# A three-layer feature-interaction tower on one core: form 0 of the left factor by DMA and ScalarE copy instead of selection matmuls

**Trace summary.** How to read it: one execution, slowest core, us unless ns; L and a number is a source line. 1 busy time by engine, 2 the same in 40 slices (tenths; PEclk the granted TensorE clock), 3 DMA queues, 4 the chain that set the end, 5 groups by cost and what they waited for, 6 DMA issues and landing times. The chain is left out here.

```text
span 359.9 us, 3518 instructions
## 1 busy us (share of the span) xinstructions
PE 302.6 (84%) x1320; PEld 100.7 (28%) x1320; DVE 270.3 (75%) x152; ACT 60.0 (17%) x111; POOL 257.8 (72%) x191
## 2 busy tenths in 40 slices
PE   0000749949999999999999999999999999998996
PEld 0000213312333332323332333333333332333426
DVE  0011289279999899999999999999999799577001
ACT  1011012022100310031012201220122040103111
POOL 5777779749889887988797889888459299436000
PEclk9999978978999999999999999999999999999998
DMA  6448579378543964494369237924961120200000
GB/s 221 73 153 252 169 183 387 57 136 325 205 78 49 319 243 77 120 386 116 66 216 381 27 72 231 362 24 86 331 246 14 46 65 0 58 0 2 0 0 0
DMA packets 50773, 51.99 MB, mean 144 GB/s; under 512 B 37474, under 2 KB 40036, under 8 KB 46532
## 3 DMA queue, kind: packets, MB, share of 16 engines
q1 hardware_dynamic: 40340, 39.92, 33.5%
q10 hardware_dynamic: 6320, 10.79, 11.3%
q0 software_dynamic: 4096, 1.06, 3.0%
HBM read 41.26 MB, written 2.10 MB: 120 GB/s over the span
## 5 line engine op out<-in xcount | busy, mean ns | idle before, releaser
L493 DVE TENSOR_TENSOR z_vector<-left,r_forms 128x2048 f32<-128x2048 f32 (+1 forms) x122 | 255.8, 2156 | 58.3 <-DMA r_forms<-x_rows 30.5
L543 PE MATMUL result<-z_vector,w_sb 128*64 128x512 f32 x920 | 210.9, 610 | 51.8 <-DVE z_vector L493 50.2
L304 POOL TENSOR_TENSOR z_pool<-r_forms,xj_forms 128x1024 f32<-128x1024 f32 x58 | 135.8, 2374 | 32.0 <-PE result L543 18.0
L288 POOL DMA_INDIRECT gathered_rows<-table,row_index x128 | 121.4, 948 | 37.4 <-issue 35.1
L543 PEld LDWEIGHTS result<-z_vector,w_sb 128*64 128x64 f32 x920 | 67.0, 141 | 189.9 <-issue 171.4
L543 PE MATMUL result<-z_pool,w_sb 128*64 128x512 f32 x232 | 53.5, 599 | 0.4 <-POOL z_pool L304 0.4
L361 ACT ACTIVATE x_sb<-result 128x512 f32<-128x512 f32 x24 | 14.3, 598 | 169.9 <-PE result L543 169.9
L472 DVE TENSOR_REDUCE d_sums<-x_sb 128x32 f32<-128x512 f32 x24 | 16.0, 673 | 19.7 <-ACT x_sb L361 19.7
L543 PEld LDWEIGHTS result<-z_pool,w_sb 128*64 128x64 f32 x232 | 15.3, 136 | 36.2 <-issue 34.6
L346 ACT ACTIVATE left<-xj_forms 128x512 f32<-128x512 f32 x32 | 18.1, 595 | 19.2 <-issue 7.6
L337 ACT ACTIVATE left<-h_form 128x512 f32<-128x512 f32 x16 | 9.6, 602 | 62.1 <-DVE z_vector L493 39.3
(11 more groups left out here) (32 smaller groups left out, 28.8 us busy)
## 6 DMA issues: line engine op xcount, KB each, us to landing
r_forms<-x_rows SPq DMA_DIRECT2D x32, 1024.0 KB, 9.8
xj_forms<-x_sb ACTq DMA_DIRECT2D x32, 256.0 KB, 5.1
h_form<-x_rows SPq DMA_DIRECT2D x16, 256.0 KB, 3.1
gathered_rows<-table,row_index POOLq DMA_INDIRECT x128, 3.3
x_rows<-gathered_rows SPq DMA_DIRECT2D x32, 64.0 KB, 2.5
w_sb<-w ACTq DMA_DIRECT2D x1, 1024.0 KB, 5.5
w_top_sb<-w_top ACTq DMA_DIRECT2D x1, 512.0 KB, 6.6
w_top_sb<-w_top ACTq DMA_DIRECT2D x1, 256.0 KB, 5.4
```

What stands on the lines that cost most here:

```text
L288: nc.gpsimd.indirect_dma_start(gathered_rows[:, half % GATHERED, g], None, table, bass.IndirectOffsetOnAxis(ap=row_index[:, at:at + 1], ax ...
L304: nc.gpsimd.tensor_tensor(z_pool[:, unit % NZP, t], forms[:, t, s0:s1], xj1_forms[form_buffer(n, p)][:, t].unsqueeze(1).broadcast_to([128, ...
L493: nc.vector.tensor_tensor(z_vector[:, unit % NV, t, 0:s1 - s0], left[:, t, bank].unsqueeze(1).broadcast_to([128, s1 - s0, C]), forms[:, t, ...
L543: done = nc.tensor.matmul(result[n][K * t:K * t + K], weights, z[:, t], start=first, stop=last)
```

**Timings so far.**

| what | value |
|---|---|
| median of 3 runs | 361.54 us |
| the profiled execution: its time, its span | 361.73 us, 359.9 us |
| busy: PE, DVE, POOL, ACT | 302.6, 270.3, 257.8, 60.0 us |
| L577, the selection matmuls: records, mean of one | 64 (16 stages, each two matmuls of two passes), 641 ns |
| DVE products waiting for L577 | 27.7 us, 5 times |
| ScalarE copies of bank 1 from xj_forms, from h_form | 32 and 16, 595 and 602 ns each |
| xj_forms<-x_sb transfers, two a stage | 32 of 256 KB, median 5.1 us from issue to landing |
| r_forms<-x_rows transfers | 32 of 1024 KB, median 9.8 us |
| GpSimd products and row gathers | 135.8 and 121.4 us busy |

**Reference program.**

```python
# B, M, D = 512, 32, 16; every width is 64
e = jnp.stack([tbl_f[ids[:, f]] for f in range(32)], axis=1)      # 512 x 32 x 16
x0 = xk = e
for W in (W0, W1, W2):                                            # 32 x 32 x 64, then 32 x 64 x 64
    xk = relu(jnp.einsum('bmd,bhd,mhk->bkd', x0, xk, W))
    outs.append(jnp.sum(xk, axis=2))
h = jnp.concatenate([*outs, dense_ctx], axis=1)                   # 512 x 208
h = jnp.maximum(h @ W_top1 + b_top1, 0.0)                         # 512 wide
h = jnp.maximum(h @ W_top2 + b_top2, 0.0)                         # 256 wide
y = h @ W_top3
```

**Modification.** TensorE's selection matmuls are gone, and the selection matrix with them. In their place ScalarE issues two DMAs a stage that read rows 0 to 31 of x_sb and write each to four partitions of a new tile xj0_form (one buffer for both layers), and then copies xj0_form into `left[:, t, 0]`, one copy for each half. VectorE waits for the copy of its own half. The new copies and DMAs stand at fixed places in ScalarE's program. The scratch space of the software DMA queue is halved, which makes room for the tile.

```diff
+        xj0_form = sb("xj0_form", [128, 2, C])
...
+            def copy_xj0(n, p):
+                at = LAYER_AT[n, p]
+                for t in range(2):
+                    act.wait_ge(xj0_loaded[t], 16 * (at + 1))
+                    if at > 0:
+
+                        act.wait_ge(z_vector_ready, 2 * VECTOR_BEFORE[LAYERS[at - 1]] + 3 + t)
+                    nc.scalar.activation(left[:, t, 0, 0:C], xj0_form[:, t, 0:C], ACT.Copy
+                                         ).then_inc(left0_copied, 1)
...
-                        act.wait_ge(selected, LAYER_AT[n + 1, p - 1] + 1)
                         for t in range(2):
+                            act.wait_ge(xj0_loaded[t], 16 * (LAYER_AT[n + 1, p - 1] + 1))
...
+            def load_xj0(n, p):
+
+                act.wait_ge(x_ready[n - 1], p + 1)
+                if LAYER_AT[n, p] > 0:
+                    act.wait_ge(left0_copied, 2 * LAYER_AT[n, p])
+                for t in range(2):
+                    rows = x_sb[n - 1][K * t:K * t + H, 0:C]
+                    act.dma_start(xj0_form[:, t, 0:C], rows.unsqueeze(1).broadcast_to([H, DELTAS, C])
+                                  ).then_inc(xj0_loaded[t], 16)
...
             copy_h(0)
             relu(0, 0)
+            load_xj0(1, 0)
             load_xj1(1, 0)
+            copy_xj0(1, 0)
             for p in range(NP - 1):
+                if p > 0:
+                    load_xj0(2, p - 1)
                 copy_xj1(1, p)
+                if p > 0:
+                    copy_xj0(2, p - 1)
                 copy_h(p + 1)
                 relu(1, p)
                 if p > 0:
                     copy_xj1(2, p - 1)
                 relu(0, p + 1)
+                load_xj0(1, p + 1)
                 load_xj1(1, p + 1)
+                copy_xj0(1, p + 1)
                 if p > 0:
                     relu(2, p - 1)
                 load_xj1(2, p)
 
             last = NP - 1
+            load_xj0(2, last - 1)
             copy_xj1(1, last)
+            copy_xj0(2, last - 1)
...
             copy_xj1(2, last - 1)
             relu(1, last)
+            load_xj0(2, last)
             load_xj1(2, last)
             act.wait_ge(top_loaded, 16 * 7)
             for k in range(N1):
                 early(k)
+            copy_xj0(2, last)
             copy_xj1(2, last)
...
-                        dve.wait_ge(selected, LAYER_AT[n, p] + 1)
+                        dve.wait_ge(left0_copied, 2 * LAYER_AT[n, p] + t + 1)
...
-            def select(n, p):
-
-                pe.wait_ge(x_ready[n - 1], p + 1)
-                if LAYER_AT[n, p] > 0:
-                    pe.wait_ge(z_vector_ready, 2 * (VECTOR_BEFORE[LAYERS[LAYER_AT[n, p] - 1]] + 2))
-                for t in range(2):
-                    done = nc.tensor.matmul(left[:, t, 0], select_sb[K * t:K * t + K],
-                                            x_sb[n - 1][K * t:K * t + K], start=True, stop=True)
-                done.then_inc(selected, 1)
...
-            select(1, 0)
             pe.wait_ge(w12_loaded, 16)
             for p in range(NP - 1):
-                layer(1, p, {1: [lambda: select(2, p - 1)]} if p > 0 else {})
+                layer(1, p)
                 vector_unit(0, p + 1, 0)
                 squares(p + 1)
                 if p > 0:
-                    layer(2, p - 1, {1: [lambda: select(1, p + 1)]})
-                else:
-                    select(1, 1)
+                    layer(2, p - 1)
             last = NP - 1
-            layer(1, last, {1: [lambda: select(2, last - 1)]})
+            layer(1, last)
             early(0)
-            layer(2, last - 1, {0: [lambda: early(1)], 1: [lambda: select(2, last), lambda: early(2)],
-                                "pool": [lambda: early(3)]})
+            layer(2, last - 1, {0: [lambda: early(1)], 1: [lambda: early(2)], "pool": [lambda: early(3)]})
             layer(2, last, {0: [lambda: early(N1)], 1: [lambda: early(N1 + 1)], "pool": [lambda: early(N1 + N2)]})
...
-    nc = bacc.Bacc("TRN2", target_bir_lowering=False, num_devices=1, dynamic_dma_scratch_size=8192)
+    nc = bacc.Bacc("TRN2", target_bir_lowering=False, num_devices=1, dynamic_dma_scratch_size=4096)
```

More of the change, by code:

```diff
@@ L110, in pool_after, with build @@
     return POOL_BEFORE[stage] + len(pool_units(*stage))
-def build(nc, table, ids, base, w0, w0_mirror, not_twice, w12, select, dense, w_top1, b_top1, w_top2, b_top2, w_top3,
+def build(nc, table, ids, base, w0, w0_mirror, not_twice, w12, dense, w_top1, b_top1, w_top2, b_top2, w_top3,
           out):
@@ L138, in build @@
         w12_sb = sb("w12_sb", [128, 2, 2, 8, K])
-        select_sb = sb("select_sb", [128, 128])
         x_sb = [sb(f"x{n + 1}_sb", [128, C]) for n in range(3)]
@@ L175, in build @@
         w12_loaded = sem("w12_loaded")
-        select_loaded = sem("select_loaded")
         top_loaded = sem("top_loaded")
@@ L185, in build @@
         xj1_loaded = [[sem(f"xj1_loaded{k}_t{t}") for t in range(2)] for k in range(2)]
-        selected = sem("selected")
+        xj0_loaded = [sem(f"xj0_loaded_t{t}") for t in range(2)]
+        left0_copied = sem("left0_copied")
         left_copied = sem("left_copied")
@@ L408, in _ @@
             act.dma_start(fold_mask[:], not_twice).then_inc(w0_loaded, 16)
-            act.dma_start(select_sb[:], select).then_inc(select_loaded, 16)
             act.dma_start(w12_sb[:], w12).then_inc(w12_loaded, 16)
@@ L622, in _ @@
             squares(0)
-            pe.wait_ge(select_loaded, 16)
-            select(1, 0)
             pe.wait_ge(w12_loaded, 16)
             for p in range(NP - 1):
-                layer(1, p, {1: [lambda: select(2, p - 1)]} if p > 0 else {})
+                layer(1, p)
                 vector_unit(0, p + 1, 0)
@@ L690 @@
                     for w in (a["L0_rec_W1"], a["L0_rec_W2"])], axis=1)
-    select = np.tile((np.arange(K)[:, None] == h).astype(np.float32), (2, 1))
     dense = a["dense_ctx"].reshape(NP, 2, TB, D).transpose(3, 1, 0, 2).reshape(D, 2, NP * TB)
@@ L695 @@
         "w0": np.concatenate([plain, squares], axis=1), "w0_mirror": mirror, "not_twice": not_twice,
-        "w12": w12, "select": select, "dense": dense,
+        "w12": w12, "dense": dense,
         "w_top1": a["W_top1"], "b_top1": a["b_top1"].reshape(N1, 128).T,
```

**Effect.** Run time went up by 8.5%.

The changed kernel takes 394.18 us (median of 10 runs, 390.35 to 400.03) against 362.45 us before (10 runs in the same comparison): 1.085 times the time, 95% interval 1.081 to 1.090. The profiled execution took 393.46 us with a span of 391.6 us, 31.7 us more than the 359.9 us of before.

The account below looks back on a forecast made before the run. The prediction took VectorE to bound the laps and TensorE only the last stages. It summed 361.5 + 25 (laps) + 5 to 8 (start) - 3 (saved matmuls) to about 390 us, 388 with some absorption, range 372 to 400.

Parts of the forecast that it names:

- The mechanism that it named for the main loss: In five laps, ScalarE's wait for layer 2's form 0 delays h_form's copy and VectorE by 5 us each: 25 us.
- the gain from the saved matmuls: On TensorE, 16 selection slots of 1.1 us go; only the last four or so count, giving back about 3 us.
- What bounds the kernel: VectorE multiplies without pause from about 105 to 282 us, its delays paid in full; TensorE limits from about 260 us.
- The transfer needs about 10.6 us: In the laps, beside big r_forms loads, the new transfer issued at about 188 us lands at 198 to 199 us.
- The start: Layer 1's first two selections: landing and copy replace a slot, some 4 us each, about 8 us, part perhaps absorbed.
- Small transfers that land within 5 us and hold nothing up: Rival in the laps: h_form isn't delayed, ending about 360 or 356 us; chances 0.07 within 1%, 0.08 faster.
- More bytes on the DMA engines in the laps: Rival set for the follow-up swap: added 8 MB slow r_forms loads, 388 us or more whatever the order; no chance given.
- A slower TensorE: Rival set for the follow-up swap: missing matmuls let TensorE's clock drop, lengthening laps, 388 us or more; no chance given.

**Why the prediction was right.**

The forecast was 388 us, slower, within 372 to 400; measured were 394.18 us against 362.45 us before. The mechanism that it named for the main loss is the one the runs show; one of its smaller terms, the gain from the saved matmuls, had the wrong sign. The main cause is the order on ScalarE. In each lap its wait for the transfer of form 0 of layer 2 stands ahead of the copy of the next pair's h_form, which VectorE needs at once. With only these two swapped, all transfers and copies kept, the kernel took 369.71 us instead of 394.18 us: 24.5 of the 31.7 us. And in the kernel before, with the transfers added but unused, one such wait in each lap in front of h_form's copy raised the time from 372.62 to 392.08 us, with the selection matmuls still in place.

Point by point:

- What bounds the kernel: VectorE through the laps. This held. Its busy time stayed at 270.3 us and its idle time before the products rose from 58.3 to 96.4 us; a pause of VectorE in a lap was paid in full: the swap took 23.7 us of pauses away (26.1 less 2.4) and 24.5 us off the time. What the forecast left out: before the change VectorE did pause, 2.0 us at 123 to 128 us for r_forms, where the forecast had it without a pause, and 2.4 us at 281 to 284 us for a selection. In the changed kernel both pauses fell away, so the 26.1 us of new ones cost 21.6 us net.
- The transfer needs about 10.6 us beside the large loads of r_forms, as xj_forms did before. In the five laps it took 10.0, 13.7, 11.2, 11.7 and 11.6 us (medians of two). VectorE was to pause 5 us in each of five laps; it paused 4.4, 6.9, 4.8, 4.6 and 4.5 us, 25.3 us in place of the 25 forecast, and 0.8 us in a sixth lap.
- The start was to cost 5 to 8 us with nothing to hide the transfer. VectorE began stage (1,1) 8.9 us later than before, and giving the first two stages back to the selection matmuls, with h_form copied first, took 6.35 us off the time (369.71 to 363.36 us). The landing in place of a matmul was sized well: some 4 us each time were forecast, 3.6 and 4.6 us measured from the ReLU to VectorE's product. What the sum left out is that the new transfers can push back those of xj_forms behind them on ScalarE's queue, and with them GpSimd's products and the gather that follows. The kernel before with unused transfers at the same places took 10 us longer, 372.62 against 362.29 us; in the one trace of it, of an execution of 368.33 us, VectorE was 7.9 us late, all of it by 138 us. In a trace of the same transfers with the extra wait this lag at the start did not appear, so its size isn't settled.
- The saved matmuls were to give back 3 us. This is the step that missed: between the end of the laps and the end of the kernel nothing came back and 1.2 us more were lost. Before its last stage VectorE waited 12.8 us for the last copy of form 0, which stands behind four ReLUs of the early top layer on ScalarE, where a selection matmul had been waited for 6.5 us. With h_form first, selections at the start and this copy moved ahead of the ReLUs, the kernel took 359.25 us against 361.46 us, and 363.36 us without that last move. So the place of that one copy cost about 4 us, and the saved matmuls are worth about 2 us, which the changed kernel's order hid.
- The forecast added 26.5 us to 361.5; measured were 31.7 us on 362.45. Against its terms the start came to 8.9 us instead of 5 to 8, the laps to 21.6 net instead of 25, and the end to 1.2 us lost instead of 3 gained. Two misses of 3 to 4 us, in the laps and at the end, had opposite signs, so that part of the closeness of 388 to 394 is luck.

The rival explanations fell for the main loss. Small transfers that land within 5 us and hold nothing up: in the laps they took 10.0 to 13.7 us. More bytes on the DMA engines in the laps: the swap kept them all and took 24.5 us off, and with the unused transfers VectorE ran from 138 to 289 us without a pause, 7.9 us late at both ends. A slower TensorE: its mean granted clock fell from 0.976 to 0.948 in the changed kernel, but in the profiled executions with the extra wait and all matmuls it was 0.965 at 391.08 us, and with h_form first 0.963 at 369.58 us; the clock doesn't explain these 21.5 us.

**What to carry to other kernels.**

When a matmul that prepares an operand is replaced by a transfer and a copy, the price isn't the copy's 0.6 us but the place of its wait in the copying engine's program: every instruction behind it inherits what is left of the landing time, which was 10 to 14 us in a lap here. Put copies that are wanted soon ahead of the wait for a transfer that is wanted later; here that order alone was worth 24.5 us. The Trainium skill ("DMA: Bandwidth & Descriptors", Rules for kernel authors) advises to issue a DMA early, compute, and wait on its semaphore late; in this kernel the compute that belongs ahead of the wait is the copy that another engine needs. And ask of the engine that is relieved whether it sets the end: some 15 us of TensorE's slots were worth about 2 us.

**What the runs showed of the hardware that was not expected.**

- A transfer of 256 KB from SBUF to SBUF landed in 3.7 us (median of four, 275 to 300 us in the kernel before) when no loads of r_forms ran, and the form's transfers in 10.0 to 13.7 us (medians of two) beside those loads. The added 8 MB (q10 went from 10.79 to 19.12 MB) cost VectorE nothing from 138 to 289 us in the trace with the unused transfers, and 7.9 us ahead of that.
- The scratch space of the software DMA queue went from 8192 to 4096 bytes with no difference in the gathers: 949 ns each against 948 ns, and 3.3 us to landing in both.
